# A two-sided feature network: order of additions and clips at the end, order of products in the first tiles

## What was changed

In the order of VectorE's additions and clips of the blocks, the clip of a block no longer stands directly behind its addition: the order is add 0, add 1, clip 0, add 2, clip 1, clip 2, add both halves of block 3, clip both halves. In the first four tiles TensorE takes the high-by-low products of a piece directly behind its two other products, where it took those of all pieces at the end of the tile.

```diff
-            def finish(g, cols, bank, done):
+            def add(g, cols, bank, done):
 
                 dve.wait_ge(group_done, done)
                 dve.wait_ge(shared_made, GROUPS + 1)
                 nc.vector.tensor_tensor(clipped[:, g, cols], bank[:, cols], shared[:, g, cols],
                                         ALU.add).then_inc(added, 1)
+
+            def clip(g, cols, done):
                 dve.wait_ge(added, done)
                 nc.vector.tensor_scalar(clipped[:, g, cols], clipped[:, g, cols], 0.0, 1.0, ALU.max,
                                         ALU.min).then_inc(clip_done, (cols.stop - cols.start) // QUARTER)
 
-            for g in range(GROUPS - 1):
-                finish(g, slice(0, BATCH), acc[g], g + 1)
+
+            whole = slice(0, BATCH)
+            add(0, whole, acc[0], 1)
+            add(1, whole, acc[1], 2)
+            clip(0, whole, 1)
+            add(2, whole, acc[2], 3)
+            clip(1, whole, 2)
+            clip(2, whole, 3)
             for i, (cols, bank) in enumerate(last_halves):
-                finish(GROUPS - 1, cols, bank, GROUPS + i)
+                add(GROUPS - 1, cols, bank, GROUPS + i)
+            for i, (cols, bank) in enumerate(last_halves):
+                clip(GROUPS - 1, cols, GROUPS + i)
...
                         pe.wait_ge(low_ready, before + 1)
                     for hb in range(HB):
                         product(s, side, hb, low, high, cols)
-                for i, at in enumerate(features):
-                    side, c = divmod(at.start - H, BATCH)
-                    cols = slice(c, c + at.stop - at.start)
 
                     pe.wait_ge(low_ready, before + i + 2)
                     for hb in range(HB):
```

## What the kernel has to compute

```python
wh = jnp.clip(white_features @ W_ft.T, 0.0, 1.0)      # 512 x 256
bh = jnp.clip(black_features @ W_ft.T, 0.0, 1.0)
x = jnp.concatenate([wh, bh], axis=1)                 # 512 x 512
x = jax.nn.relu(x @ W1.T + b1)                        # 512 x 32
x = jax.nn.relu(x @ W2.T + b2)                        # 512 x 32
evaluation = x @ W3.T + b3                            # 512 x 1
return evaluation * side_to_move[:, None]
```

## Where the time went without the edit

| | us |
|---|---|
| Time, median of 3 runs (116.32 to 116.54) | 116.36 |
| Time of the profiled execution | 116.15 |
| Its span in the profile | 114.4 |
| TensorE matmul busy (515) | 110.7 |
| VectorE busy (128) | 102.7 |
| ScalarE busy (69) | 70.9 |
| TensorE's granted clock, mean share of full speed | 0.999 |

### One profiled run, no edit

How to read it: one execution, slowest core, us unless ns; L and a number is a source line. 1 busy time by engine, 2 the same in 40 slices (tenths; PEclk the granted TensorE clock), 3 DMA queues, 4 the chain that set the end, 5 groups by cost and what they waited for, 6 DMA issues and landing times.

```text
span 114.4 us, 1407 instructions
## 1 busy us (share of the span) xinstructions
PE 110.7 (97%) x515; PEld 89.1 (78%) x515; DVE 102.7 (90%) x128; ACT 70.9 (62%) x69; POOL 14.1 (12%) x29
## 2 busy tenths in 40 slices
PE   5999999999999999999999999999999999999982
PEld 2588888888888888888888888888888888788950
DVE  0579799999999999999999999999999999995861
ACT  4446776789689934999906999790770997000000
POOL 2000000000006000023000027993000000000000
PEclk9999999999999999999999999999999999999999
DMA  3999999999989999999999999999880000000000
GB/s 92 310 345 407 424 424 416 412 412 416 412 263 423 297 267 282 369 417 401 229 275 405 416 405 180 240 330 376 315 356 7 0 0 0 0 0 6 0 0 1
DMA packets 7438, 29.53 MB, mean 258 GB/s; under 512 B 1264, under 2 KB 1272, under 8 KB 7432
## 3 DMA queue, kind: packets, MB, share of 16 engines
q1 hardware_dynamic: 6056, 26.22, 58.5%
q0 software_dynamic: 1376, 3.23, 15.0%
HBM read 29.45 MB, written 0.00 MB: 257 GB/s over the span
## 4 chain that ended last, share of the span: by engine, by line
PE 91%; DMA 3%; DVE 2%; issue 1%; ACT 0%; SPq 0%; DVEq 0%
PE acc L438 53%; PE p L484 6%; PE p L483 6%; PE p L482 6%; PE acc L483 5%; PE acc L484 5%; PE acc L482 5%; PE acc L536 4%; DMA raw<-packed 3%; DVE clipped L407 1%; PE p L571 0%; ACT high L266 0%; DVE clipped L410 0%; PE p L553 0%; PE p L546 0%
## 5 line engine op out<-in xcount | busy, mean ns | idle before, releaser
L266 ACT ACTIVATE high<-raw 128x1280 fp32r<-128x1280 f32 (+3 forms) x45 | 44.8, 1031 | 8.3 <-DMA raw<-packed 8.2
L311 DVE TENSOR_TENSOR low<-raw,high 128x1280 fp32r<-128x1280 f32 (+3 forms) x33 | 30.6, 961 | 2.1 <-ACT high L266 1.6
L292 ACT ACTIVATE sums_high<-sums 128x1280 fp32r<-128x1280 f32 x16 | 20.2, 1272 | 16.1 <-DVE sums L336 14.4
L438 PE MATMUL acc<-high 128*128 128x512 f32 (+1 forms) x90 | 27.9, 392 | 0.1
L438 PE MATMUL acc<-high,low 128*128 128x512 f32 (+1 forms) x90 | 27.4, 385 | 0.0
L438 PE MATMUL acc<-low,high 128*128 128x512 f32 (+1 forms) x90 | 26.5, 384 | 0.0
L374 DVE TENSOR_TENSOR sums_low<-sums,sums_high 128x1280 fp32r<-128x1280 f32 x16 | 23.1, 1482 | 0.0
L438 PEld LDWEIGHTS acc<-high 128*128 128x128 f32 x90 | 16.8, 191 | 4.6 <-DVE high L356 0.6
L438 PEld LDWEIGHTS acc<-high,low 128*128 128x128 f32 x90 | 16.9, 190 | 3.4
L438 PEld LDWEIGHTS acc<-low,high 128*128 128x128 f32 x90 | 16.6, 188 | 3.4
L384 DVE TENSOR_TENSOR low<-raw,high 128x2560 fp32r<-128x2560 f32 x5 | 13.9, 2820 | 0.0
(11 more groups left out here) (78 smaller groups left out, 112.4 us busy)
## 6 DMA issues: line engine op xcount, KB each, us to landing
raw<-packed SPq DMA_DIRECT2D x38, 640.0 KB, 9.2
low<-packed POOLq DMA_DIRECT2D x6, 512.0 KB, 9.2
raw<-packed SPq DMA_DIRECT2D x2, 384.0 KB, 4.3
raw<-packed SPq DMA_DIRECT2D x2, 256.0 KB, 4.1
w_sb<-w1t POOLq DMA_DIRECT2D x1, 64.0 KB, 7.6
w_diag<-w2t POOLq DMA_DIRECT2D x4, 4.0 KB, 6.5
w_diag<-w3t POOLq DMA_DIRECT2D x4, 0.1 KB, 6.5
b_col<-b POOLq DMA_DIRECT2D x4, 0.1 KB, 6.5
```

Source lines behind the costliest of these rows:

```text
L266: nc.scalar.activation(high[:, s, cols], raw[:, s, cols], ACT.Copy).then_inc(high_ready, 1)
L292: nc.scalar.activation(sums_high[:, b, cols], sums[:, b, cols], ACT.Copy).then_inc(sums_high_ready, 1)
L311: nc.vector.tensor_tensor(low[:, s, cols], raw[:, s, cols], high[:, s, cols].bitcast(f32), ALU.subtract).then_inc(low_ready, 1)
L438: return nc.tensor.matmul(acc[side * HB + hb][:, cols], w[:, s, hb * P:(hb + 1) * P], x[:, s, start + cols.start:start + cols.stop], start ...
```

## Measured

Run time stayed within half a per cent, down by 0.29%.

The kernel took 116.03 us after the change (median of 16 runs, 115.74 to 116.34) and 116.31 us before it (16 runs beside them, 116.00 to 116.65). The ratio is 0.9971, with a 95% interval of 0.9958 to 0.9983: by the ratio faster by 0.34 us, between 0.20 and 0.49 (the two medians lie 0.28 us apart). The profiled execution after took 116.19 us, with a span of 114.4 us; single executions of one kernel lie 0.6 us and more apart, so the traces are compared stretch by stretch and not by their spans.

What follows compares the result with a forecast made beforehand. VectorE was taken to bound both places: its low parts at the last seven-product block hide the start's gain, and its end stretch shrinks from 2.40 to 2.14 us. Thus 0.26 us earlier, 116.11 us; range 115.90 to 116.33.

Steps and rivals of the forecast that it cites:

- The sum for the end: VectorE, third addition to last clip: 0.60 + 0.34 + 0.34 + 0.33 + 0.33 + 0.20 = 2.14 us, was 2.40; kernel ends 0.26 us earlier.
- The way to the other side: VectorE's end: operations do not overlap in the new order, stretch takes 2.68 us, kernel 116.64 us; chance of slower 0.07.
- The start earns nothing: Last seven-product block: TensorE, 0.3 us early, waits 0.45 us instead of 0.14 for VectorE's low parts; the end gains nothing.
- the stream from the second tile on should run about 0.3 us earlier: TensorE's start: high-by-low products of the first piece fill the first tile's gap, so later tiles run about 0.3 us earlier.
- The 0.35 us of idle time that I wanted to fill: First tile: TensorE idle 0.35 us ahead of the second piece, released by ScalarE's rounding; high-by-low products were to fill it.

## Review

### Why the prediction was right, and where one step of it missed

The main cause of the measured 0.34 us is the order of VectorE's additions and clips at the end, and in it that of the last block's two halves: two additions, then two clips. A clip that stands directly behind its own addition starts 0.80 us after it (0.53 us for a half), because it waits for the addition's result; behind an addition that it does not need it starts 0.61 us after it. With the whole new order of additions and clips, and the first tiles as before, the kernel took 0.9976 of the time before (0.28 us less, 0.06 to 0.51), and from the third addition to VectorE's first operation of the small layers it needed 2.94 us in place of 3.21.

- **The sum for the end.** I had forecast 2.14 us from the third addition to the last clip in place of 2.40, by letting each operation that need not wait start 0.09 us before the one ahead of it ends. The trace shows 2.14. Nothing hid behind it: VectorE's first operation of the small layers came 0.27 us earlier, counted from the third addition. The interval of the measured 0.34 us, 0.20 to 0.49, holds the 0.26 us of the sum, so the difference between them needs no cause. (116.36 less 0.26 is 116.10 us; the forecast said 116.11.)
- **The way to the other side.** That the operations would not overlap, and the end come 0.28 us later, did not happen: a clip of 0.43 us was followed after 0.34 us.
- **What the sum did not say.** It treated the new order as one thing. Taken apart, two additions and then two clips of the halves alone shorten the stretch by 0.40 us, while interleaving the whole blocks alone lengthens it by 0.13. The change gains because the first is larger than the second; by the rows the halves alone are the better change, with 2.81 us against 2.94, though both kernels took 0.9971 of the time before.
- **The start earns nothing: right, with the size of the wait missed.** With the first tiles' new order alone the kernel took 0.9997 of the time (0.9979 to 1.0014). My reason was that TensorE waits at the last seven-product block for VectorE's low parts of the next pair, whatever it does earlier. The traces bear that out: in all six in which VectorE has its old work there, TensorE waits, 0.04 to 0.31 us, and its product comes 2.87 to 2.88 us after VectorE's start. When VectorE was given 512 columns there in place of 2560, the wait was gone and the kernel took 0.9974 of the time before. But the wait did not grow from 0.14 to 0.45 us: it was 0.31 us with the whole change and 0.12 us with the start's order alone. And VectorE does not work without a gap up to there: before the change it waits 0.44 us for a transfer at 20.28 us and 0.28 us for ScalarE at 70.17. As TensorE ends neither gap, the conclusion holds.
- **The step that missed: "the stream from the second tile on should run about 0.3 us earlier".** In the profiled execution after the change it began at 7.86 us, against 7.82 before, with 0.45 us idle for the second tile's data; with the start's order alone it began at 8.18. That arrival moves from execution to execution: ScalarE began the tile between 6.14 and 7.59 us in the eight traces of this study. In the new order TensorE's first product of that tile came 0.77 to 0.78 us after ScalarE's start in all three traces with that order (7.09 to 7.86, 7.40 to 8.18, 6.48 to 7.26), so it follows the arrival. With the old order it came 0.77 to 0.79 us after in three of five traces, and there the new order had little to gain. I had taken one execution's arrival, 6.64 us, for a fixed one. The 0.35 us of idle time that I wanted to fill was that of the weight loads, too: between the products themselves the row ahead of the second piece ends at 5.18 us (4.70 + 0.48, a modelled end) and the next begins at 5.33, so 0.15 us. The miss is not seen in the time, since TensorE waits at the block in any case.
- **What stays open.** With VectorE relieved, the new order of the first tiles gave 0.9968 against 0.9974 without it. These two cannot be told apart, so it is not known what the start would be worth if VectorE did not end the wait. Nor does the interval of the start alone shut out a gain of up to 0.24 us.

The Trainium skill, VectorE: DVE Perf Modes, section "The DRAIN you can't avoid", reports that a semaphore after each of eight copies cost nothing against one after the last. What cost time here is not that an addition raises a semaphore, which it does in both orders, but that the clip directly behind it waits for it: 0.80 us against 0.61 us from start to start. The Trainium skill, Perfetto Trace Analysis, section "DVE / Act Engine Instruction (TENSOR_ADD, Activation, etc)", says that an operation's semaphore is raised only once all its bytes are acknowledged as written. The trace agrees: the dependent clip came 0.11 us after the addition's recorded end (107.57 + 0.69 to 108.37), while after the change an independent one began before it (108.48 against 107.87 + 0.69).

### What to carry to other kernels

In a short tail on one engine, count the distances between starts, not the lengths: each operation that needs the one directly ahead of it costs some 0.2 us more here than one that does not, so put an independent operation in between. Do it only behind the last point that another engine paces; ahead of it the saving turns into waiting, and work moved past that point costs its full distance. Before an engine is made to start earlier, look whether its next data will be there, in more than one execution, and look along its whole stream for a place where it already waits for another engine, even by 0.1 us; a list of the larger waits does not show it, the distance between starts does.

### What the runs showed that was not expected

A wait of TensorE costs more than its idle time. Behind the wait at the last seven-product block the first two products of the new stretch take 0.56 us before (97.72 to 98.28) and 0.56 us in the trace after (98.02 to 98.58), as against 0.45 us for the same two in the kernel whose wait was taken away (97.96 to 98.41). From the block's last product to the last of the shared parts' operations, which waits for that stretch's products, it is 6.14 us before (97.35 to 103.49) and 5.87 us without the wait (97.73 to 103.60): 0.27 us for a wait of 0.14. That is near the 0.30 us (0.03 to 0.57) by which the time fell. The granted clock was 1.00 of full speed through the stretch from 90 to 103 us of the kernel before. The weight loads show one difference. Behind the wait the first load begins together with its product, at 97.72; where the wait was taken away it begins 0.23 us ahead of its product at 97.96. Before, and then with the wait taken away:

```profile
97.72 0.30 PEld L438 LDWEIGHTS acc<-high 128*128 128x128 f32 x2 [0.40 <-DVE low L384]
```

```profile
97.73 0.41 PEld L438 LDWEIGHTS acc<-high 128*128 128x128 f32 x2
```

Whether this is why the first products behind a wait come slower was not tried.

The traces also show where much of the difference between the profiled executions comes from. In the six traces in which VectorE has its old work at the last seven-product block, the third addition comes 87.28 to 87.33 us after VectorE's operation that waited for a transfer near 20 us (107.57 against 20.28 before, 107.87 against 20.58 after), while that operation itself begins between 20.27 and 20.93 us. So the arrival of data moved the end of these executions by up to 0.66 us, more than the 0.27 us by which the new order shortens it.
